# New orders at the ends of the graph part and high-part products first, in a graph-attention and transformer kernel

**Profile.** How to read it: one execution, slowest core, us unless ns; L and a number is a source line. 1 busy time by engine, 2 the same in 40 slices (tenths; PEclk the granted TensorE clock), 3 DMA queues, 4 the chain that set the end, 5 groups by cost and what they waited for, 6 DMA issues and landing times.

```text
span 698.0 us, 11512 instructions
## 1 busy us (share of the span) xinstructions
PE 668.9 (96%) x4350; PEld 616.0 (88%) x4350; DVE 495.0 (71%) x1178; ACT 389.9 (56%) x707; POOL 15.6 (2%) x29
## 2 busy tenths in 40 slices
PE   6998999999999989989999999999999999999994
PEld 5898999999999979979888898889998888888894
DVE  5988778595777876559773697638697646866483
ACT  3433736546474646337664765647585747656561
POOL 1000000000000000010000000000000000000000
PEclk9999999999999999999999999999999999999998
DMA  8834253453726343136432054203563311452001
GB/s 314 289 123 178 103 217 136 180 212 128 275 94 239 136 181 135 69 136 242 160 117 88 14 210 165 107 18 137 204 243 136 136 69 55 169 204 83 3 1 46
DMA packets 15119, 100.43 MB, mean 144 GB/s; under 512 B 2484, under 2 KB 2784, under 8 KB 5856
## 3 DMA queue, kind: packets, MB, share of 16 engines
q1 hardware_dynamic: 11888, 89.18, 35.6%
q0 software_dynamic: 1936, 9.86, 3.6%
q10 hardware_dynamic: 1248, 0.74, 0.4%
HBM read 98.96 MB, written 0.81 MB: 143 GB/s over the span
## 4 chain that ended last, share of the span: by engine, by line
issue 65%; PE 25%; DVE 5%; ACT 2%; DMA 1%; POOL 1%; ACTq 0%; DVEq 0%; POOLq 0%
PE bank L1173 7%; PE bank L1175 7%; PE bank L1174 7%; PE bank L1267 3%; PE bank L1310 2%; DVE w_lo L704 1%; DMA iota<-in_iota 1%; POOL rs_out L352 1%; DVE prod L763 1%; DVE elu L865 0%; ACT elu L448 0%; ACT elu L453 0%; DVE elu L822 0%; PE bank L1251 0%; ACT w_hi L397 0%
## 5 line engine op out<-in xcount | busy, mean ns | idle before, releaser
L704 DVE TENSOR_TENSOR w_lo<-raw,w_hi 128x2304 fp32r<-128x2304 f32 (+3 forms) x62 | 149.5, 2414 | 21.6 <-ACT w_hi L397 19.3
L397 ACT ACTIVATE w_hi<-raw 128x2304 fp32r<-128x2304 f32 (+3 forms) x78 | 156.9, 2032 | 7.6 <-PE bank L1175 7.5
L1173 PE MATMUL bank<-act_hi,w_hi 128*128 128x256 f32 (+2 forms) x384 | 114.4, 298 | 3.6 <-DVE act_lo L730 3.1
L1173 PE MATMUL bank<-w_hi,hid_hi 128*128 128x384 f32 (+1 forms) x328 | 112.6, 343 | 0.7 <-DVE hid_lo L1100 0.7
L1173 PE MATMUL bank<-w_hi,act_hi 128*128 128x384 f32 x312 | 108.8, 349 | 2.8 <-ACT h_nat L422 1.4
L1175 PE MATMUL bank<-w_hi,hid_lo 128*128 128x384 f32 (+1 forms) x328 | 110.0, 335 | 0.0
L1174 PE MATMUL bank<-w_lo,hid_hi 128*128 128x384 f32 (+1 forms) x328 | 109.8, 335 | 0.0
L1174 PE MATMUL bank<-act_lo,w_hi 128*128 128x256 f32 (+2 forms) x384 | 108.3, 282 | 0.0
L1175 PE MATMUL bank<-act_hi,w_lo 128*128 128x256 f32 (+2 forms) x384 | 108.2, 282 | 0.0
L1175 PE MATMUL bank<-w_hi,act_lo 128*128 128x384 f32 x312 | 105.2, 337 | 0.0
L1174 PE MATMUL bank<-w_lo,act_hi 128*128 128x384 f32 x312 | 105.2, 337 | 0.0
(11 more groups left out here) (146 smaller groups left out, 934.9 us busy)
## 6 DMA issues: line engine op xcount, KB each, us to landing
raw<-in_slabs SPq DMA_DIRECT2D x72, 1152.0 KB, 5.2
av<-in_avec POOLq DMA_DIRECT2D x8, 768.0 KB, 4.5
bias<-dist_dram POOLq DMA_DIRECT2D x1, 2304.0 KB, 10.0
raw<-in_slabs SPq DMA_DIRECT2D x2, 672.0 KB, 4.0
res<-in_x SPq DMA_DIRECT2D x2, 384.0 KB, 3.7
av<-in_a POOLq DMA_DIRECT2D x1, 768.0 KB, 4.7
out<-v_nat SPq DMA_DIRECT2D x2, 384.0 KB, 2.4
raw<-in_slabs SPq DMA_DIRECT2D x2, 312.0 KB, 3.2
```

The lines of the kernel that those rows point to most:

```text
L397: nc.scalar.activation(w_hi[0:rows, r, 0:n], raw[0:rows, r, 0:n], ACT.Copy)\
L704: nc.vector.tensor_tensor(w_lo[0:rows, r, 0:n], raw[0:rows, r, 0:n], w_hi[0:rows, r, 0:n].bitcast(F32), ALU.subtract)\
L1173: nc.tensor.matmul(to, a_hi, b_hi, start=start, stop=False)
```

**Starting point.**

| | before |
|---|---|
| median of 3 runs | 700.42 us (699.74 to 702.36) |
| the profiled execution: its time | 699.65 us |
| its span | 698.0 us |
| its mean granted clock of TensorE | 0.992 |

**Computes.**

```python
def gat_layer(x, W, a_s, a_d, b, edge_index, concat):
    h = (x @ W).reshape(n, H, C)
    e = leaky_relu(alpha_s[src] + alpha_d[dst], 0.2)   # alpha_s, alpha_d: h weighted by a_s, a_d
    e = exp(e - segment_max(e, dst)[dst])
    alpha = e / (segment_sum(e, dst)[dst] + 1e-16)
    out = segment_sum(h[src] * alpha[:, :, None], dst)
    return (out.reshape(n, H * C) if concat else out.mean(axis=1)) + b
...
h = elu(gat_layer(layernorm(x), W1, ..., b1))          # 8 heads of 768 features
x = x + gat_layer(h, W2, ..., b2)                      # 1 head
h = layernorm(x)
for i in range(4):
    nx = t5_layer_norm(h, ln1[i])
    q, k, v = nx @ attn_q[i], nx @ attn_k[i], nx @ attn_v[i]      # 12 heads of 64
    h = h + softmax(q k^T + bias) v @ attn_o[i]
    nx = t5_layer_norm(h, ln2[i])
    y = relu(nx @ ffn_wi[i]) @ ffn_wo[i]
    if i in (1, 3):
        y = y + moe_ffn(nx, gate_w, w1, w2)            # 8 experts of 96, the best 2 per token
    h = h + y
return x + t5_layer_norm(h, ln_f)
```

**Change tried.**

- Start: iota is loaded as one row and spread over the partitions by a product with a row of ones; the casts of the indices wait for less. The first slab comes and is split in two halves, and its first product runs half by half. One one-hot group fewer stands ahead of it, and the product for dist comes later.
- Last heads: the bias of b2 is added late instead of early; the last alphas, weight splits and elu steps are taken in another order on VectorE and ScalarE.
- Last attention (head GH): products in the order 0, 2, 1, 3, so token block 0 is whole first; the row is written by VectorE; the last block is read from PSUM; maximum, exp, weights, transposes, aggregation and variance go block by block.
- Borders: by_features, by_tokens, the outputs, the expert products and the base product take both products with the high activations of all their chunks first (a wait on the high part), and then those with the low activations. In even layers wi writes bank 1 instead of 0. keep_busy has smaller counts in several places.

The diff, cut to its core:

```diff
@@ -366,7 +377,12 @@
                 head_vectors(i, avec[i])
             pool.wait_ge(alpha_ready, GH)
             head_vectors(GH, a2)
-            power(2)
+            pool.wait_ge(var0_ready, 1)
+            nc.gpsimd.tensor_tensor(rs_out[:, 0:1], rs_in[:, 0:1], minus_half[:, 0:1], ALU.pow)\
+                .then_inc(rstd0_ready, 1)
+            pool.wait_ge(rs_ready, 2)
+            nc.gpsimd.tensor_tensor(rs_out[:, 1:2], rs_in[:, 1:2], minus_half[:, 1:2], ALU.pow)\
+                .then_inc(rstd_ready, 1)

...
+            act.dma_start(iota[:, :], iota_in.unsqueeze(0)).then_inc(iota_loaded, 16)
             act.dma_start(idx_i[:, 0, :], src.rearrange("(p c) -> p c", p=P)).then_inc(idx_loaded, 16)
             act.dma_start(idx_i[:, 1, :], dst.rearrange("(p c) -> p c", p=P)).then_inc(idx_loaded, 16)
-            act.dma_start(iota[:, :], iota_in.partition_broadcast(P)).then_inc(idx_loaded, 16)
...
             act_high(0, 0)
-            split(0, 0, first=True)
+            act.wait_ge(first_loaded, 16)
+            nc.scalar.activation(w_hi[:, 0, 0:SLAB // 2], raw[:, 0, 0:SLAB // 2], ACT.Copy).then_inc(first_hi_ready, 1)
             act_high(0, 1)
+            act.wait_ge(raw_loaded[0], 16)
+            nc.scalar.activation(w_hi[:, 0, SLAB // 2:], raw[:, 0, SLAB // 2:], ACT.Copy).then_inc(hi_ready, 1)
+            split(0, 1, first=True)
+            h_copy(0, 0, 0, 0, 4)
             act.wait_ge(dist_full, 1)
             nc.scalar.activation(dist[:, :], bank[0][0:H, 0:REL], ACT.Copy).then_inc(dist_ready, 1)
-            split(0, 1, first=True)
-            h_copy(0, 0, 0, 0, 4)
...
             split(GH - 1, 3)
-            elu_all(GH - 1, LAST_BANKS, act_hi)
             split_pos(0, 0)
             split_pos(0, 1)
-            for g in range(4):
+            for g in (0, 2, 1, 3):
+                if g == 3:
+                    act.wait_ge(alpha_ready, GH + 2)
                 h_copy(GH, g, GNN_SLABS - 2, 0, g)
-            row_spread(GH)
-            graph_exp(GH)
-            graph_pT(GH, 0)
+            for b in range(NB):
+                act.wait_ge(gmax_ready, GH + 1 + b)
+                nc.scalar.activation(z_sb[:, b, :], e_sb[:, b, :], ACT.Exp, scale=-1.0,
+                                     bias=gmax[:, b:b + 1]).then_inc(gexp_ready, 1)
+            for d in range(NB):
+                act.wait_ge(gpT_full, GH + 1 + d)
+                nc.scalar.activation(gpT[:, 0, :, d * P:(d + 1) * P], halves(4 + d)[:, :, 0:P],
+                                     ACT.Copy).then_inc(gpT_ready, 1)
...
-                dve.wait_ge(idx_loaded, 48)
+                dve.wait_ge(idx_loaded, 32)
                 nc.vector.tensor_copy(idx_b[:, :, :], idx_i[:, :, :].rearrange("p e c -> p c e"))
-                own.link(nc.vector.tensor_copy(iota_b[:, :, :], iota[:, :].unsqueeze(2).to_broadcast([P, N, 2])))
+                dve.wait_ge(iota_full, 1)
+                own.link(nc.vector.tensor_copy(iota_b[:, :, :],
+                                               bank[6][:, 0:N].unsqueeze(2).to_broadcast([P, N, 2])))
...
-            for n in range(3):
-                one_hots(n)
+            one_hots(0)
+            one_hots(1)
             act_low(0, 0)
-            split(0, 0)
+            dve.wait_ge(first_hi_ready, 1)
+            nc.vector.tensor_tensor(w_lo[:, 0, 0:SLAB // 2], raw[:, 0, 0:SLAB // 2],
+                                    w_hi[:, 0, 0:SLAB // 2].bitcast(F32), ALU.subtract).then_inc(first_lo_ready, 1)
             act_low(0, 1)
-            for n in range(3, 5):
+            dve.wait_ge(hi_ready, 1)
+            nc.vector.tensor_tensor(w_lo[:, 0, SLAB // 2:], raw[:, 0, SLAB // 2:],
+                                    w_hi[:, 0, SLAB // 2:].bitcast(F32), ALU.subtract).then_inc(lo_ready[0], 1)
+            for n in range(2, 5):
...
                     alphas(i + 2, u, 0)
-                    split(i * 4 + 8, 0)
-                    alphas(i + 2, u, 1)
-                    split(i * 4 + 9, 1)
+                    if last and u == 1:
+                        alphas(i + 2, u, 1)
+                        split(i * 4 + 8, 0)
+                    else:
+                        split(i * 4 + 8, 0)
+                        alphas(i + 2, u, 1)
+                        split(i * 4 + 9, 1)
+
+            with own.loop(0, GH // 2 - 2, 2 * (2 + 2 + 3)) as it:
+                head_pair(it)
+            head_pair(GH // 2 - 2, last=True)
             graph_max(GH - 1)
-            elu_all(GH - 2, between=lambda: graph_norm(GH - 1))
+            graph_norm(GH - 1)
+            elu_all(GH - 2)
+            elu_min(GH - 1, 0)
+            split(GNN_SLABS - 3, 1)
+            elu_min(GH - 1, 1)
+            elu_top(GH - 1, 0)
+            elu_low(GH - 1, 0, act_hi, act_lo)
             split(GNN_SLABS - 2, 2)
+            elu_min(GH - 1, 2)
+            elu_top(GH - 1, 1)
...
-            for half in range(2):
-                alphas(GH, 0, half)
-            graph_max(GH)
-            graph_norm(GH, divide=False)
-
+            dve.wait_ge(small_loaded, 5 * 16)
+            for b in range(NB):
+                ins = nc.vector.tensor_tensor(res[:, b, :], res[:, b, :], b2_sb[:, :], ALU.add)
+            own.link(ins)
+
+            dve.wait_ge(av_loaded, (GH + 1) * 16)
+            for tok in range(NB):
+                for half in range(2):
+                    g = 2 * half + tok
+                    if g < 3:
+                        dve.wait_ge(h_ready, GH * 4 + (half + 2 * tok + 1))
+                        source = h_nat[:, 0, tok, cols(half)]
+                    else:
+                        dve.wait_ge(slab_used, GNN_SLABS)
+                        source = bank[g][:, 0:HALF]
+                    hold(g)
+                    for v in range(2):
+                        ins = nc.vector.tensor_tensor_reduce(
+                            out=prod[:, 2 * half + v, :], in0=source, in1=av[:, v, cols(half)],
+                            scale=1.0, scalar=0.0, op0=ALU.mult, op1=ALU.add,
+                            accum_out=apart[:, 2 * v + tok, half:half + 1])
+                        if half == 1 and v == 0:
+                            own.link(ins)
+                            nc.vector.tensor_scalar(srcrow[:, tok, :], apart[:, tok, 0:1].to_broadcast([P, P]),
+                                                    apart[:, tok, 1:2], None, ALU.add).then_inc(row_ready, 1)
+                own.link(ins)
+                nc.vector.tensor_tensor(alpha[:, 1, tok:tok + 1], apart[:, 2 + tok, 0:1], apart[:, 2 + tok, 1:2],
+                                        ALU.add).then_inc(alpha_ready, 1)
+            dve.wait_ge(row_full, GH + 1)
+            dve.wait_ge(gpT_full, GH)
+
+            def last_leaky(b):
+
+                dve.wait_ge(alpha_ready, GH + 1 + b)
+                own.link(nc.vector.tensor_scalar(z_sb[:, b, :], bank[7][:, 0:N], alpha[:, 1, b:b + 1], None, ALU.add))
+                own.link(nc.vector.scalar_tensor_tensor(e_sb[:, b, :], z_sb[:, b, :], 0.2, z_sb[:, b, :],
+                                                        ALU.mult, ALU.max))
+
+            def last_max(b):
+
+                hold(H)
+                nc.vector.tensor_tensor_reduce(
+                    out=e_sb[:, b, :], in0=e_sb[:, b, :], in1=mask[:, b, :], scale=-1.0, scalar=BIG,
+                    op0=ALU.add, op1=ALU.min, accum_out=gmax[:, b:b + 1]).then_inc(gmax_ready, 1)
+
+            def last_weights(b):
+
+                dve.wait_ge(gexp_ready, GH * 2 + (b + 1))
+                nc.vector.tensor_tensor_reduce(
+                    out=e_sb[:, b, :], in0=z_sb[:, b, :], in1=count[:, b, :], scale=1.0, scalar=0.0,
+                    op0=ALU.mult, op1=ALU.add, accum_out=gsum[:, b:b + 1]).then_inc(gp_ready, 1)
+
+            last_leaky(0)
+            last_max(0)
+            last_leaky(1)
+            last_weights(0)
+            last_max(1)
+            last_weights(1)
+            dve.wait_ge(gp_ready, GH + NB)
+            own.link(nc.vector.tensor_scalar(gsum[:, :], gsum[:, :], 1e-16, None, ALU.add))
+            own.link(nc.vector.reciprocal(grec[:, :], gsum[:, :]))
+
+            for tok in range(NB):
+                for half in range(2):
+                    dve.wait_ge(agg2_full, 2 * tok + (half + 1))
+                    own.link(nc.vector.scalar_tensor_tensor(x1[:, tok, cols(half)], bank[2 * half + tok][:, 0:HALF],
+                                                            grec[:, tok:tok + 1], res[:, tok, cols(half)],
+                                                            ALU.mult, ALU.add))
+                    ins = nc.vector.bn_stats(stats[:, tok, half, :], x1[:, tok, cols(half)])
+                own.link(ins)
+                own.link(nc.vector.bn_aggr(mv[:, tok, :], stats[:, tok, :, :]))
+                nc.vector.tensor_scalar(rs_in[:, tok:tok + 1], mv[:, tok, 1:2], 1e-5, None, ALU.add)\
+                    .then_inc(rs_ready if tok else var0_ready, 1)
             for g in range(4):
```

(190 more changed lines are left out.)

52 lines of the change are left out of this document (31 added, 21 removed).

**After the run.** New time over old: 0.9765, so faster.

| | before | after |
|---|---|---|
| median | 700.29 us (699.74 to 702.36, 4 runs) | 684.79 us (684.37 to 685.78, 4 runs) |
| span of the profiled execution | 698.0 us | 682.7 us |
| its mean granted clock of TensorE | 0.992 | 0.997 |

The ratio is 0.9765, 95% interval 0.9741 to 0.979: 15.5 us less, where 12.9 were forecast. The time lies inside the range.

A forecast was written before the change was run, and what follows sets the result against it. TensorE was taken to bound the kernel (matmuls cover 96% of the span). The terms 3 + 4.5 + 1.5 + 4 = 13 us led from 700.4 to 687.4 us; the prediction was 687.5 us, range 681 to 693.

The forecast's parts named there:

- start: Kernel start: layernorm freed from the iota wait by about 2 us, first product earlier; 3 us in all.
- last attention: End of the graph part, last alpha block to normalised tokens: PSUM read, row on VectorE, work by blocks; together 4.5 us.
- last heads: Last head of the graph part: earlier alphas remove most of TensorE's 1.8 us wait for srcrow; counted as 1.5 us.
- borders and layers: Layer borders: high-part products need only act_hi, less filler; with outputs, experts and base product, 4 us.
- the prediction's premise: Whole kernel: with TensorE the bound, the change can gain only where TensorE has nothing useful to do.
- half a microsecond of the border: Layer borders: products with the high part need only act_hi, available about half a microsecond earlier.
- The residual step: End of the graph part: this step, at 299.08 before, should begin about 3.5 us sooner.
- The overlap of the two blocks in variance and power: End of the graph part: variance and power of token block 0 overlap block 1, 1 us more.
- The rival forecast: After the borders: less filler and small new waits lower TensorE's clock, gains are eaten, 704 us; chance of slower 0.02.

**Why the prediction was right in its time, and wrong in its parts.**

The change took 15.5 us off (700.29 to 684.79 us), where 12.9 were forecast from four terms. The main cause is time in which TensorE waited or ran filler, and a stretch at half the clock: in the profile 11.1 of the 15.3 us are idle time of TensorE, 3.3 us are busy time between head 7 and layer 0, most of it filler (22 records of 0.115 us), and 1.8 us are products between heads 0 and 1 that no longer run at half the clock; elsewhere its busy time grew by 0.9 us. By place it is 2.5 us at the start, 4.0 between heads 0 and 1, 3.0 at head 7, 3.2 from there to the first product of layer 0, and 2.7 in the layers.

That the time fell into the range is luck in part. The four terms, 13 us, brought 11.3 (rounded each: start 2.5 for 3, last attention 3.2 for 4.5, last heads 3.0 for 1.5, borders and layers 2.7 for 4), and 4.0 us came where nothing was forecast.

- **The step that failed: "the last heads", 1.5 us, and nothing for the first.** The largest single piece was not seen. The change also takes the b2 add (1.82 us) and a weight split (2.55 us) away from ahead of head 0's elu on VectorE; the move of the split is not among the lines of the diff shown. That gave 4.0 us: with these two moves alone in the kernel before, the time was 697.44 us against 701.34, and the attention weights of heads 0 and 1 were copied 26.9 us apart instead of 30.9. Of the 4.0 us, 2.2 are idle time and 1.8 are products at full instead of half the clock, so the prediction's premise, that only time without useful work can be gained, fell short too. The prediction took the list of TensorE's waits for the borders and srcrow, and passed over its lines for the elu (1.9 us) and for h_nat (1.4 us) and over the fourth slice of the page (52 to 70 us), in which TensorE was busy for 8 tenths; behind those waits stood VectorE and ScalarE in a chain, and the moves shortened it.
- **Neither move alone gave anything that the times show**: 700.28 us with the b2 add late, 700.65 us with the splits moved, 700.19 us before (and 0.5 to 0.6 us between the copies in the profiles). Each brought the last wait forward by 2.05 us, but TensorE then stood idle for about 2.96 us in one piece instead of 1.92 and 1.41 us in two, and was granted half the clock for 3.4 us on work without slack. That work took 14.7 to 14.8 us instead of 13.2; with filler in the wait it was 13.2 again, at full clock. In the kernel before, the half clock lay between the two waits: the work behind the second wait was released by ScalarE's copy, and the slower products only shortened that wait, as the trace reads. The two moves together leave 1.1 us idle, and no half clock follows.
- **Head 7** (the term of the last heads) brought 3.0 us instead of 1.5: in the kernel before TensorE waited 1.8 us for srcrow, as counted, and another 1.4 us for e_sb (the attention weights of the head), which was not counted; both are gone after. A wait of 1.5 us for a weight split stands later in the kernel after, where 0.6 us for act_lo stood. No run parted the orders of this head, so that is read from the traces alone.
- **The last attention was overcounted.** From the end of the last head's products to the first product of layer 0 it was 19.5 us (288.87 to 308.36) and is 15.9 us (279.83 to 295.76): 3.6 us, where 4.5 and half a microsecond of the border had been set (3.2 us counted from the copy of head 7's weights, since the kernel after loses 0.4 us between that copy and the end of those products). The residual step (the sum of aggregate and residual) was to begin 3.5 us sooner; counted from the end of the products it begins 2.25 us sooner (10.21 us behind it became 7.96). The overlap of the two blocks in variance and power was sized right at 1 us: from the residual step to the first normalised tokens it took 6.35 us and takes 5.42. Going block by block gained less than thought, and in the trace VectorE is nearly full in it: from the first alpha product of the last block (280.04) to the end of the last weights (285.6) it takes 5.6 us, where it took 6.4 (289.60 to 296.0), with its operations halved in size and more in number. And the aggregation of block 0, whose weights were copied by 285.45, began at 286.20, because TensorE takes block 1's transposes (285.70) first. This too is read from the traces.
- **The start** was set at 3 us. With the new start alone the kernel took 698.35 us against 700.19, 1.6 us less by the ratio; the 2.5 us of the profiles contain the scatter of the start, since the copy of head 0's weights lay between 57.2 and 59.2 us in five profiles with the old start and between 54.7 and 55.9 in three with the new one. The first product came 5.2 us earlier, but a one-hot group and the dist product now stand behind it. Part of the scatter is filler. With the start alone, the 24 filler products ahead of the first transposes took 4.67 us, and in the kernel after 2.79. The transposes followed them without a pause, at 11.06 us (though the last normalised tokens were there by 9.8) and at 8.90, and the copy of head 0's weights lay 1.13 us apart.
- **The borders** were right in kind: the 3.1 us of waits for act_lo are gone, and the order of the products is worth 2.2 us in the profile (0.5 at the first border, 1.7 in the layers). The 4 us counted for the borders compare with 2.7 us in the layers and 0.5 at the first border. TensorE is busy for 376.1 us from layer 0 on in the kernel before and for 376.4 us in the kernel after, so what the layers gained is all idle time.
- The rival forecast, that less filler would lower the clock behind the borders and eat the gain (704 us), did not come true in the kernel after (0.997 on average, 0.992 before). It was right that the clock can eat such a gain, but at another place and in kernels with half of the change.

**What to carry to other kernels.**

Where TensorE's idle time has two waits close together, don't price one edit by the wait that it shortens: look in the trace for a half clock behind the waits that are left, and whether it falls on work with slack or without. Here two edits that measured as nothing alone were worth 3.6 us together (4.0 us between the two copies), so a chain that keeps TensorE waiting is best shortened by all that can leave it before it is judged. Follow each wait of TensorE back through the engine that ends it: work on VectorE that nobody needs yet (here a bias add) costs its full length when it stands in front of that chain: the add of 1.82 us held it up by 2.06 us. Filler in front of work that will be ready early holds it up too: in one run the first transposes waited for filler alone for more than 1 us.

**What the runs showed of the hardware that was not expected.**

A wait of 2.97 us and one of 2.95 us were each followed by 3.4 us at a granted clock of 0.50; waits of 1.1 to 1.2 us in three kernels at the same place were not, and neither was filler in place of the wait. The length of a wait alone doesn't decide it. In the kernel before, 1.92 us of idle time was followed by about 1 us of products at full clock and then by the half clock, while 1.81 us at head 7 was followed by none. At the start, 3.89 us was followed by the half clock (the 12 transposes behind it took 2.79 us, in the kernel after 1.47); with the b2 add late alone, 3.24 us at the same place was not (1.56 us), but a wait of 2.21 us for the first weight split was, and the half clock fell on the first products. That run's copy of head 0's weights was the latest of all, at 59.23 us. The price of the stretch between heads 0 and 1 was 1.5 to 1.6 us on full work, and by the trace nothing in front of another wait. The Trainium skill, "TensorE: Matmul & The Clock Gate", section "What's actually happening", has the same two levels, 1.2 and 2.4 GHz, and says that the window in which activity is judged runs freely and does not start with the kernel; by that rule the same wait need not meet the same clock each time. One trace bears on it. With both moves alone, a stretch at half the clock came at the first products of layer 0:

```profile
304.00:305.00 1.00, 0.49 (x3) 1.00 0.96 355
305.00:306.00 1.00, 0.88 (x5) 0.66 1.01 382
306.00:307.00 1.00, 1.00 (x6) 0.50 1.02 378
307.00:308.00 1.00, 1.00 (x7) 0.50 1.03 392
```

The kernel before has the same instructions and the same waits there (0.58 and 0.74 us) at a granted clock of 1.00, and takes 609.9 us from head 1's copy to the end, the other 611.0. From the first product of layer 0 to the first with the tile spread it was 5.84 us in the kernel before and 7.03 us here, so 1.2 us of the gain of both moves was given back in the profiled execution by a stretch that nothing in the edit there explains. Whether it is the phase of the window or something else stays open.

The column of the granted clock doesn't tell the whole speed in the first microseconds. Filler and transposes at the start of the kernel after, and then of the kernel before with the new start alone:

```profile
1.86 3.62 PE L1443 MATMUL bank<-zeros 128*128 128x256 bf16 x16
6.27 2.79 PE L1443 MATMUL bank<-zeros 128*128 128x256 bf16 x24
...
6.55 4.67 PE L1321 MATMUL bank<-zeros 128*128 128x256 bf16 x24
11.06 1.47 PE L1231 MATMUL bank<-ident,h_nat 128*128 128x128 f32 x12
```

The first 16 products took 0.226 us each, the 24 behind them 0.116 us in one run and 0.195 us on average in the other, and the column says 1.00 for all of these stretches.

A filler product of 128x128 in float32 is two records of 0.115 us, so 24 of them took 5.5 us: filler is to be counted by its records.
